# State-space stage: POOL makes the product of h with C ahead of the product of u with B

**Profile.** The page is one execution under the profiler, slowest core; times in us unless marked ns, Lnnn a source line. Parts: engine busy times, 40 slices in busy tenths (PEclk is TensorE's granted clock), DMA queues, the critical chain, the costliest instruction groups (busy, mean ns, idle before and its releaser), DMA issues. The chain is left out here.

```text
span 1014.8 us, 14051 instructions
## 1 busy us (share of the span) xinstructions
PE 773.6 (76%) x4492; PEld 582.8 (57%) x4492; DVE 751.0 (74%) x1375; ACT 519.7 (51%) x808; POOL 659.2 (65%) x545
## 2 busy tenths in 40 slices
PE   6899999999953254657777767777776768999985
PEld 5787778778822133435545544655545546778764
DVE  3467767776755474558999898998989996777774
ACT  3444444434343251634566666566576344566666
POOL 0224523443341555588999999999999993666766
PEclk9999999999976576557787988778798669999998
DMA  4000000000011555555555555555555540001102
GB/s 113 22 1 23 21 21 0 21 21 0 0 29 47 125 132 137 128 195 213 206 209 204 213 203 207 210 205 213 205 213 203 206 177 1 1 22 32 32 21 63
DMA packets 45608, 108.88 MB, mean 107 GB/s; under 512 B 3502, under 2 KB 21297, under 8 KB 45556
## 3 DMA queue, kind: packets, MB, share of 16 engines
q1 hardware_dynamic: 45556, 108.23, 30.2%
HBM read 98.26 MB, written 9.96 MB: 107 GB/s over the span
## 5 line engine op out<-in xcount | busy, mean ns | idle before, releaser
L1379 DVE TENSOR_TENSOR_SCAN h_sb<-decays,xb_sb 128x1024 f32<-128x1024 f32 x128 | 292.2, 2283 | 49.1 <-POOL hc_sb L1065 33.9
L1058 POOL TENSOR_TENSOR xb_sb<-u_sb,bn_sb 128x1024 f32<-128x1024 f32 x128 | 299.1, 2356 | 24.4 <-DMA bn_sb<-rows_bc 18.4
L1130 PE MATMUL y<-ident_sb,hc_sb 128*128 128x128 f32 x1024 | 181.9, 339 | 40.1 <-POOL hc_sb L1065 40.1
L1253 ACT ACTIVATE decays<-dt_sb,a_neg_sb 128x1024 f32<-128x1024 f32 x128 | 142.4, 1113 | 117.3 <-DVE h_sb L1379 117.2
L1130 PEld LDWEIGHTS y<-ident_sb,hc_sb 128*128 128x128 f32 x1024 | 162.4, 179 | 67.0 <-POOL hc_sb L1065 45.9
L1065 POOL TENSOR_TENSOR hc_sb<-h_sb,cn_sb 128x1024 f32<-128x1024 f32 x48 | 112.9, 2352 | 53.1 <-issue 31.4
L1119 PE MATMUL side<-bc_sb,pick_sb 96*128 96x512 bf16 x160 | 77.3, 483 | 82.4 <-DVE hc_sb L1386 82.4
L1386 DVE TENSOR_TENSOR hc_sb<-h_sb,side 128x512 f32<-128x512 f32 x160 | 107.1, 669 | 32.5 <-issue 16.2
L1119 PEld LDWEIGHTS side<-bc_sb,pick_sb 96*128 96x128 bf16 x160 | 17.0, 106 | 127.0 <-DVE hc_sb L1386 121.0
L727 ACT ACTIVATE probs_sb<-score,negmax_sb 128x128 f32<-128x128 f32 (+3 forms) x64 | 47.4, 740 | 78.5 <-DVE negmax_sb L758 78.3
L509 POOL TENSOR_SCALAR var_eps_sb<-mv_sb 128x8 f32<-128x8 f32 x15 | 4.1, 275 | 126.3 <-DVE mv_sb L814 125.7
(11 more groups left out here) (224 smaller groups left out, 1648.3 us busy)
## 6 DMA issues: line engine op xcount, KB each, us to landing
bn_sb<-rows_bc SPq DMA_DIRECT2D x128, 512.0 KB
cn_sb<-rows_bc SPq DMA_DIRECT2D x48, 512.0 KB
rows_bc<-rows_f_sb SPq DMA_DIRECT2D x8, 704.0 KB
xin_sb<-L_attn_x SPq DMA_DIRECT2D x8, 512.0 KB, 3.6
out<-out_sb SPq DMA_DIRECT2D x16, 256.0 KB, 2.2
q_sb<-q SPq DMA_DIRECT2D x1, 384.0 KB
scale_sb<-scale SPq DMA_DIRECT2D x1, 384.0 KB
lora_a_sb<-lora_a SPq DMA_DIRECT2D x1, 96.0 KB
```

What stands on the lines that cost most here:

```text
L1058: pool.tensor_tensor(xb[:, g % DEEP, :], u[:, b % 2], bn[:, g % DEEP, :], ALU.mult).then_inc(xb_ready, 1)
L1130: mm = pe.matmul(y[:, chunk(c)], hc[:, g % 4, chunk(c)], ident[:], is_transpose=True, start=n == 0 and c % HC == 0, stop=n == N - 1, skip_ ...
L1253: act.activation(decays[:, T * (g % 2):T * (g % 2) + T], dt[:, b % 2], ACT.Exp, scale=a_neg[:, n:n + 1]).then_inc(a_ready, 1)
L1379: dve.tensor_tensor_scan(h[:, g % 4, :], decays[:, T * (g % 2):T * (g % 2) + T], xb[:, g % DEEP, :], 0.0, ALU.mult, ALU.add).then_inc(scan ...
```

**Timings so far.**

- time, median of 3 (lowest to highest): 1023.31 us (1009.85 to 1026.16)
- profiled execution, time and span: 1016.64 us, span 1014.8 us
- busy: TensorE, VectorE, ScalarE, POOL: 76%, 74%, 51%, 65% of the span
- scans (VectorE, L1379): 128 x 2283 ns
- products with B (POOL, L1058): 128 x 2356 ns
- products with C (POOL, L1065): 48 x 2352 ns
- rows of B, rows of C (DMA issues): 128 and 48, 512.0 KB each

**Reference program.**

```python
# second layer, "attention" part: a state-space model; x is (8, 1024, 128), N = 16 states
z = jax.nn.sigmoid(x @ Wz + bz)
x_ssm = x @ Wx + bx
Bm = x @ WB + bB
C = x @ WC + bC
dt = jax.nn.softplus(x @ Wdt + bdt)
A = -jnp.exp(A_log)
A_bar = jnp.exp(dt[..., None] * A)
x_db = x_ssm[..., None] * (dt[..., None] * Bm[..., None, :])
def ssm_step(h, inp):            # over the 1024 tokens
    a_t, x_t, c_t = inp
    h_new = a_t * h + x_t
    y_t = jnp.einsum('bdn,bn->bd', h_new, c_t)
    return (h_new, y_t)
...
return (y_ssm * z) @ Wout + bout
```

**Change tried.** In the loop of POOL the product with C of the step before is made first, and `scale_b` for the scan three steps on follows.

```diff
             for g in range(STEPS + 1):
                 b, n = divmod(g, N)
+                if g and (g - 1) % N in POOL_STEPS:
+                    times_c(g - 1)
                 if g + DEEP - 1 < STEPS:
                     scale_b(g + DEEP - 1)
-                if g and (g - 1) % N in POOL_STEPS:
-                    times_c(g - 1)
```

**Predicted.** The prediction took the reads of B and C rows to bound the state-space stage. DMA gaps of 4 x 1.1 us x 7 batches, about 30 us, on a time otherwise staying at 1020 us, gave its forecast of 1053 us, range 1020 to 1078 us.

**After the run.** Run time went up by 20.5%.

The changed kernel takes 1225.71 us (median of 4 runs, 1213.28 to 1233.54) against 1016.58 us for the kernel before (median of 4, 1006.29 to 1026.16): slower by a factor of 1.2048, 95% interval 1.1949 to 1.2147. The profiled execution took 1213.28 us, its span is 1211.5 us.

What follows compares the result with a forecast made beforehand.

Steps and rivals of the forecast that it cites:

- the stream of rows bounds the stage: State-space stage, about 320 to 840 us: reads of the B and C rows set the pace, no engine is full.
- The place where the order hurts: POOL's loop: the B row four steps on is asked for 4.7 us after the C row landed, two rows under way.
- the later product with B: POOL's product with B, and the scan that needs it, come 2.3 us later, behind the product with C.
- 0.7 to 1.7 us of DMA idleness: DMA stream, before the awaited row: it lands at 8.3 to 9.3 us instead of 7.62 us.
- 28 intervals: State-space stage: the gap arises in four intervals of three steps in each of 7 batches; intervals of two steps are spared.
- the 2.54 us per row: Later batches: at 208 GB/s one 512 KB row takes about 2.5 us; four rows of 2.54 us make 10.16 us.
- the awaited row: B row four steps on: lands 3.6, perhaps 4.6 us after issue, at 8.3 to 9.3 us instead of 7.62 us.
- the forecast 30 us: State-space stage, all gaps together: 4 x 1.1 us x 7 batches, about 30 us.
- a harmless case: First batch, at 124 GB/s: two rows under way last over 8 us, so no DMA idleness was expected there.
- the bound of the range: Whole kernel: the predicted time reaches at most 1078 us, with 1020 us at the lower end.
- The prediction's rival: DMA stream: slack, or the new request joins without a gap; time stays at 1020 us (chance of within 2%: 0.33).

**Why the prediction was wrong: a dry queue costs far more than its gap.**

**The main cause.** In the six steps of sixteen in which POOL makes a product with C, the changed order asks for the next row of B one product later, behind the wait for the row of C. The DMA queue then runs dry at times, and behind a dry queue the rows, which are read by 8 of the 16 DMA engines, land about 4.1 us apart instead of 2.54, for many rows on. One dry queue forced on the kernel before, by a wait at one of its 128 steps, took it from 1024.15 to 1072.6 us. With a fifth buffer for the rows of B, which keeps the queue filled, the changed order took 1024.56 us, where with four it had taken 1225.71. Of the 175 distances between rows 94 more than before are of the slow kind (119 against 25); at 1.6 us each that is some 150 us of the 209 by which the kernel became slower, an estimate from the landing records.

**What was right.** That the stream of rows bounds the stage, and not an engine: with the rows on all 16 DMA engines and nothing else changed the kernel before took 970.46 us instead of 1024.15. The place where the order hurts: the prediction had the next row of B asked for 4.7 us after the row of C landed, with only two rows still under way. At the four gaps of the trace after that find the queue dry, the request is issued 4.8 to 4.9 us after that landing, behind two rows. And that the later product with B is no term of its own: the changed order with a fifth buffer and the old order with four agree within 0.4%. VectorE's 223.7 us of idle time for the product with B, which looks like the cause on the page of the kernel after, is the wait for rows passed on.

**The step that failed.** The prediction priced a dry queue at its gap, "0.7 to 1.7 us of DMA idleness", in 28 intervals, and added up 30 us. It gave the time behind a gap no term, because it took the 2.54 us per row for a constant of the later batches. They are not: the stream has two rates, and it was the change that chose between them; at the slow rate 94 more rows cost some 150 us. The gap was mis-sized as well. The prediction had the awaited row land 3.6 to 4.6 us after its issue, 8.3 to 9.3 us after the row of C; at the four dry gaps it landed 6.5 to 6.8 us after its issue and 11.4 to 11.6 us after the row of C, which makes the gap 3.7 to 4.0 us. Yet the bare gaps are the small part: with only four of them they come to some 15 us, as the stream, once slow, seldom ran dry again. With the rows on 16 engines, where a dry queue has no after-effect, the changed order cost 40.2 us. That this is near the forecast 30 us is partly luck, as row times, number and size of the gaps all differ there.

**What the profile before had shown.** A stretch of the first batch moved 124 GB/s at a DMA share of 0.52, one of the later batches 208 GB/s at 0.53. The prediction noted both and used the slow rate only as a harmless case, in which two rows last over 8 us and no queue runs dry. Two rates at one share and with one shape of transfer ask for a reason, and the first batch is also the one that starts from an empty queue. A stream that can be slow in the first batch can be slow again, and the bound of the range had to hold all batches at the first one's rate. The distances say how much that is: 175 rows at 4.2 us are 735 us, against the 509.7 us that the stage's landings took.

**The other side.** The prediction's rival was that the time would stay near 1020 us, because the stream had slack or took the new request without a gap. It had no slack, and at one gap the DMA share fell to 0.27 in a window of 4 us.

**What stays open.** Why the rows are slow behind a dry queue. By the records of completion the 8 engines finish a row in a pattern that stays much the same within a phase and changes at a gap: where the rows of the traces before and after come about 4.1 us apart the last engine is 0.2 to 1.7 us behind the first, where they come 2.54 us apart 0.8 to 3.3 us; at the gap at 761 us it falls from 0.93 to 0.41 us. The engines seem to start together behind a gap and then to disturb each other; this is argued and not shown, and the two ranges overlap. The Trainium skill, "DMA: Bandwidth & Descriptors", section "Latency and other measured facts", tells of copies between HBM tensors whose rate halves at certain row pitches and infers streams in lock step; no run here changed a pitch. Open too is what brings the fast rate back. In the kernel with the forced gap it came back around a write of rows from the chip to DRAM (completions at 614 to 630 us), a transfer of another shape. But in the kernel before the only write in the slow stretch ended at 391.5 us, and the rows stayed 4.1 us apart until 433 us; they sped up right behind two 8 KB transfers of instructions at 432.3 and 433.2 us. In the kernel after a write at 474 to 488 us left the rate slow as well. A small transfer that disturbs the engines' pattern may be enough; no run tested this.

**What to carry to other kernels.**

When a profile shows two transfer rates at the same DMA share and the same shape of transfer, treat the higher rate as one that can be lost, and put a range's bound at the lower one. Before moving an instruction that frees a DMA buffer, count the transfers still under way at the moment of the next, later request; if they last less long than the new transfer needs to land (6.5 to 6.8 us from issue here), add a buffer with the move. See too how many DMA engines a broadcast transfer uses: putting a dimension of 16 outermost instead of one of 8 took 5% off the kernel before, and the stream came back at its full rate behind each gap.

**What the runs showed of the hardware that was not expected.**

- Rows of 512 KB, read by 8 DMA engines as 4 KB pieces that repeat, land 2.54 us or 4.0 to 4.4 us apart (208 or 124 GB/s) at one DMA share of 0.51 to 0.53. A dry queue switches the stream from the first to the second: so it was behind the one that was forced and behind three of the four of the changed kernel that found it at 2.54 us. Behind the forced one it stayed there for some 80 us.
- The same rows over 16 engines move 213 to 216 GB/s at a share of 0.9 in the two windows of 60 us shown above, and 229 to 242 GB/s at a share near 1.05 in windows of 4 us next to a gap, at most a sixth above the fast rate of 8 engines at half the share. This rate comes back at once after a gap.
